# Batch 0 of an attention block on eight cores: the last v chunk staged under tile 6, both first u chunks of batch 1 under tile 7

**Trace summary.** How to read it: one execution, slowest core, us unless ns; L and a number is a source line. 1 busy time by engine, 2 the same in 40 slices (tenths; PEclk the granted TensorE clock), 3 DMA queues, 4 the chain that set the end, 5 groups by cost and what they waited for, 6 DMA issues and landing times.

```text
span 243.9 us, 3178 instructions; the slowest of 8 cores (242.2 to 243.9 us)
## 1 busy us (share of the span) xinstructions
PE 237.4 (97%) x1191; PEld 200.0 (82%) x1191; DVE 177.3 (73%) x279; ACT 136.7 (56%) x182; POOL 69.1 (28%) x61
## 2 busy tenths in 40 slices
PE   7999899989999999999999999999999999999995
PEld 5688688867888888888888888888888888888994
DVE  2699879787999567677998657677778655959611
ACT  2087649967465294567465295567555556575300
POOL 2031699304029960022028960022022000000000
PEclk9999999999999999999999999999999999999999
DMA  7962306848803707345642807345652828083141
GB/s 182 281 191 51 127 0 129 190 87 249 204 5 56 205 0 158 103 81 178 129 131 43 215 1 150 111 82 177 129 132 36 215 48 217 5 187 108 51 129 43
DMA packets 17076, 29.38 MB, mean 120 GB/s; under 512 B 4002, under 2 KB 4260, under 8 KB 17060
## 3 DMA queue, kind: packets, MB, share of 16 engines
q1 hardware_dynamic: 17056, 29.17, 48.4%
q10 hardware_dynamic: 4, 0.00, 0.0%
HBM read 9.24 MB, written 4.19 MB: 55 GB/s over the span
## 4 chain that ended last, share of the span: by engine, by line
PE 83%; DVE 8%; DMA 5%; SPq 1%; issue 1%; ACT 0%; ACTq 0%
PE scores L562 28%; PE sums L590 11%; PE sums L591 10%; PE sums L592 10%; DMA front<-in_x 3%; PE stage L529 2%; DMA pt_raw<-blocks 2%; PE stage L531 2%; PE stage L530 2%; PE scores L549 2%; PE stage L516 2%; PE stage L518 2%; PE stage L517 2%; DVE local L867 2%; PE scores L553 1%
## 5 line engine op out<-in xcount | busy, mean ns | idle before, releaser
L762 ACT ACTIVATE probs<-scores,neg_max 128x1024 f32<-128x1024 f32 x32 | 35.6, 1112 | 36.9 <-DVE neg_max L1003 36.7
L998 DVE STREAM_TRANSPOSE blocks<-probs 128x1024 f32<-128x1024 f32 x30 | 37.2, 1240 | 14.9 <-ACT probs L769 14.9
L1003 DVE TENSOR_REDUCE neg_max<-scores 128x1 f32<-128x1024 f32 x32 | 38.9, 1214 | 11.5 <-PE scores L562 10.4
L590 PE MATMUL sums<-pt_hi,v_hi 128*128 128x512 f32 x112 | 44.3, 396 | 0.9 <-DVE pt_lo L987 0.9
L591 PE MATMUL sums<-pt_lo,v_hi 128*128 128x512 f32 x112 | 43.8, 391 | 0.0
L592 PE MATMUL sums<-pt_hi,v_lo 128*128 128x512 f32 x112 | 43.6, 390 | 0.0
L987 DVE TENSOR_TENSOR pt_lo<-pt_raw,pt_hi 128x1024 fp32r<-128x1024 f32 x28 | 34.9, 1245 | 11.8 <-ACT pt_hi L753 11.7
L1224 POOL TENSOR_TENSOR u_lo<-u_sum,u_hi 128x512 fp32r<-128x512 f32 x14 | 18.5, 1321 | 82.8 <-ACT u_hi L731 82.7
L769 ACT ACTIVATE probs<-probs,row_inv 128x1024 f32<-128x1024 f32 x31 | 35.7, 1152 | 8.7 <-DVE row_inv L1008 8.7
L753 ACT ACTIVATE pt_hi<-pt_raw 128x1024 fp32r<-128x1024 f32 x28 | 29.2, 1050 | 14.6 <-issue 9.8
L562 PE MATMUL scores<-z_hi,u_hi 128*128 128x512 f32 x112 | 34.7, 391 | 0.0
(11 more groups left out here) (147 smaller groups left out, 373.2 us busy)
## 6 DMA issues: line engine op xcount, KB each, us to landing
pt_raw<-blocks SPq DMA_DIRECT2D x60, 256.0 KB, 4.7
resid<-in_x SPq DMA_DIRECT2D x8, 512.0 KB, 5.8
out<-resid SPq DMA_DIRECT2D x7, 512.0 KB, 5.4
front<-in_x SPq DMA_DIRECT2D x4, 512.0 KB, 8.6
front<-in_x SPq DMA_DIRECT2D x2, 1024.0 KB, 6.5
out<-resid SPq DMA_DIRECT2D x4, 128.0 KB, 2.0
wq_sb<-in_L_conv_Wq SPq DMA_DIRECT2D x1, 256.0 KB, 6.0
wk_sb<-in_L_conv_Wk SPq DMA_DIRECT2D x1, 256.0 KB, 6.9
```

Source lines behind the costliest of these rows:

```text
L590: pe.matmul(sums[:, c, :], v_hi[:, t, w], pt_hi[:, slot, j, :], start=(t == 0), stop=False)
L762: act.activation(probs[:, s % 2, :].rearrange("p (q t r) -> p q t r", q=QUADS, r=Q32) if by_move else probs[:, s % 2, :], scores[s % 2][:] ...
L998: dve.transpose(blocks[:, slot, :, :, at], probs[:, s % 2, :].rearrange("p (q t r) -> p q t r", q=QUADS, r=Q32)).then_inc(turned, 1)
L1003: dve.tensor_reduce(neg_max[:, s % 2:s % 2 + 1], scores[s % 2][:], AX.X, ALU.max, negate=True).then_inc(max_done, 1)
```

**Timings so far.**

| | before |
|---|---|
| device time, median of 2 runs | 245.95 us (245.8 to 246.1) |
| time of the profiled execution | 245.7 us |
| its span, slowest core (core 2) | 243.9 us |
| spans of the 8 cores | 242.2 to 243.9 us |
| TensorE matmuls busy | 237.4 us, 97% |
| VectorE busy | 177.3 us, 73% |
| ScalarE busy | 136.7 us, 56% |
| GpSimd busy | 69.1 us, 28% |
| share of TensorE in the chain that ended last | 83% |
| share of VectorE, of DMA in that chain | 8%, 5% |

**Task.**

```python
def _L0_conv_ref(x, Wq, bq, Wk, bk, Wv, bv, rel_h, rel_w):      # x: 32, 256, 32, 32
    q = jnp.einsum('oc,bcn->bon', Wq, xf) + bq[None, :, None]
    k = jnp.einsum('oc,bcn->bon', Wk, xf) + bk[None, :, None]
    v = jnp.einsum('oc,bcn->bon', Wv, xf) + bv[None, :, None]
    content_content = jnp.einsum('bci,bcj->bij', q, k)
    rel = (rel_h + rel_w).reshape(c, n)
    content_position = jnp.einsum('cp,bcj->bpj', rel, q)
    attention = jax.nn.softmax(content_content + content_position, axis=-1)
    out = jnp.einsum('bcj,bij->bci', v, attention)
    return out.reshape(b, c, w, h)
...
    # _gn: group normalisation, 16 groups
    x = x + _L0_conv_ref(_gn(x), L0_conv_Wq, L0_conv_bq, L0_conv_Wk, L0_conv_bk, L0_conv_Wv, L0_conv_bv, L0_conv_rel_h, L0_conv_rel_w)
```

**Modification.** The last v chunk of batch 0 goes from the slot of tile 4 to that of tile 6, the first u chunk of batch 1 from tile 6 to tile 7, ahead of the second, which stays. ScalarE and VectorE read them at other places in their lists. The order of the uses of the two banks stays v 3 of batch 0, u 0 and u 1 of batch 1, so v 3 and u 1 share a bank.

```diff
 SLOTS = {
-    "first": {0: [("mean", 0), ("u", 2), ("u", 3)], 1: [("var", 0)], 2: [], 3: [], 4: [("v", 3)], 5: [], 6: [("u", 0)],
-              7: [("u", 1)]},
+    "first": {0: [("mean", 0), ("u", 2), ("u", 3)], 1: [("var", 0)], 2: [], 3: [], 4: [], 5: [], 6: [("v", 3)],
+              7: [("u", 0), ("u", 1)]},
@@ scalar, batch 0
                 normalise(0, s)
                 if s == 6:
+                    v_high(0, 3)
+                if s == 7:
                     u_high(1, 0)
-                if s == 7:
                     u_high(1, 1)
...
                 if s == 4:
                     z_high(1, 1)
-                if s == 5:
-                    v_high(0, 3)
@@ vector, first_batch
                 row_max(0, 6)
-                v_low(0, 3)
                 turn(0, 5)
                 turned_low(0, 5)
                 invert(0, 6)
+                turned_low(0, 6)
+                row_max(0, 7)
+                v_low(0, 3)
+                turn(0, 6)
                 u_add(1, 0)
-                row_max(0, 7)
-                turned_low(0, 6)
+                invert(0, 7)
                 u_add(1, 1)
-                turn(0, 6)
-                invert(0, 7)
                 turn(0, 7)
                 turned_low(0, 7)
```

**After the run.** Run time went up by 2.6%.

| | before | after |
|---|---|---|
| device time, median | 245.89 us (245.59 to 246.2, 8 runs) | 252.35 us |
| ratio after to before | | 1.0264 (95% interval 1.025 to 1.0279) |
| profiled execution: time, span of the slowest core | 245.7, 243.9 us | 252.0, 250.2 us |
| spans of the 8 cores | 242.2 to 243.9 us | 248.1 to 250.2 us |
| mean granted clock of the cores | 0.998 to 1.000 | 0.985 to 0.993 |

The kernel became slower by 6.46 us. Runs in which one die was slowed as a whole, which happens to this kernel before and after, are left out of the ratio; without them the times after are 251.94 to 253.12 us (8 runs).

A forecast was written before the change was run, and what follows sets the result against it. TensorE, its matmuls busy for 97% of the span, was taken to bound the kernel. 245.95 + 4.8 us for the later value product gave 250.75; a clock fall of 1 to 2.5 us led to 252.3 us, range 250.2 to 254.2.

The forecast's parts named there:

- the wait and its releaser: Late in batch 0, TensorE was to wait before u 1 of batch 1 until `v_low` had read v 3.
- TensorE stands idle for some 5.5 us: Between u 0, over by about 51.7 us, and u 1 of batch 1, TensorE was to wait for `v_low`.
- `v_low` over at 57.2 us: In VectorE's list, second `turned_low` until about 55.4, row maximum until about 56.6, `v_low` until about 57.2 us.
- The loss without the clock: First value product 5.0 us later, less some 0.2 from small later waits: 4.8 us added to 245.95.
- The clock: After the idle time TensorE's clock should fall, with some microseconds of matmuls at half rate: 1 to 2.5 us more.
- The value product at about 58.6 us: Six matmuls of u 1, 0.23 us apart, were to put the first value product 5.0 us later than 53.60.
- The way to end not slower: VectorE and ScalarE, free of the v chunk in tiles 5 and 6, bring `v_low` by 51 us; time about 246 us.

**Why the prediction was right.**

The main cause of the slowdown is that the last v chunk of batch 0 was read too late: `v_low`, VectorE's read of it, stood behind both `pt_lo` and the row maximum of tile 7, and u 1 of batch 1 needs the bank that it frees. TensorE, whose matmuls fill 96% of the span and which has no idle time later to make up for it, stood still for 4.2 us on the slowest core, and ran its next matmuls at half the clock. With `v_high` and `v_low` alone put ahead of the first `pt_hi` and `pt_lo` the kernel took 246.91 us against 246.35, where the changed one took 252.35 against 245.89. With the old slots alone put back, and the late `v_low` kept, it took 253.21 us against 246.35: the move of the chunks in TensorE's list didn't bring the loss.

- The forecast was 252.3 us (250.2 to 254.2) and slower; the time was 252.35. The direction, the wait and its releaser were forecast, and the total came out nearly exact, but by luck: two terms were off in opposite directions.
- The step "TensorE stands idle for some 5.5 us" was mis-sized. It was 4.2 us on the slowest core and 3.8 to 4.2 on all eight. The prediction assumed that the blocks would land as before and so had `v_low` over at 57.2 us, taken from core 2 of the kernel before, on which the first `pt_hi` started at 51.14 us. In the changed kernel the blocks landed earlier, that `pt_hi` started at 49.83 us on core 2, and `v_low` was over at 55.91, 1.3 us ahead of the forecast. From there on the list ran as forecast: 6.06 us from the start of `pt_hi` to the end of `v_low`, both forecast (57.2 less 51.14) and, within 0.02 us, measured.
- The loss without the clock was put at 4.8 us. With the wait filled by 16 matmuls of zeros, which kept the clock at full speed, the kernel took 250.39 us against 246.35, a loss of 4.0 us (3.1 to 4.8).
- The clock was put at 1 to 2.5 us, 1.5 in the sum. It was about 2.4 us, which is 6.46 less 4.0 (1.7 to 3.4 by the interval of the run with the filled wait): on the slowest core eleven matmuls started 0.43 us apart in place of 0.23. What was missed is that the slowest of eight cores ends the kernel: in the profile after, cores 6 and 7 stay at the lower level for longer (mean clock 0.985 and 0.986 against 0.991 to 0.993), and those two had the longest spans. In all eight runs behind the ratio the slowest core was one with a mean clock of 0.984 to 0.986. The Trainium skill, "TensorE: Matmul & The Clock Gate", part 1, gives 426.7 ns between the starts of matmuls 512 wide in the lower state and about 216 ns in the full one; the trace agrees at the lower level (0.43 us) and shows 0.227 us at the full one in this kernel, where the measurement decides.
- "The value product at about 58.6 us" came true on core 2 (58.69), but by another sum: TensorE started u 1 1.2 us earlier than forecast and then ran it at half speed.
- The way to end not slower, that VectorE and ScalarE run far enough ahead for `v_low` to come by 51 us, did not come about: blocks still had to land before the first `pt_hi`, and `v_low` came behind it. With `v_low` placed ahead of that landing it was over at 50.85 us.
- Not forecast: 0.4 us that TensorE waits before the scores of tile 6 for an exponential, since the v chunk no longer stands under tile 4. The kernel with `v_high` and `v_low` early has it too, and with the old slots put back it is gone. Whether it has a share in the rest of 0.56 us stays open, since the 0.95 us that core 2 had waited for the first `pt_lo` is gone in return.

**What to carry to other kernels.**

When chunks go through two banks in turn, look at the time at which a bank's last reader is done and not only at the time at which the bank is written: here, moving a chunk next to the one that follows it in the same bank left no room for a reader that stands late in another engine's list. Put the reads of a bank, on every engine that reads it, ahead of operations that wait for a DMA, if the data are there; here this held up no `pt_lo` and was worth 5.9 us (6.46 less 0.56, by the medians). And price a stall of TensorE with what follows it: here 4.0 us of loss brought some 2.4 more through the clock, on the core that decides the time.

**What the runs showed that had not been expected.**

The clock's fall had very different costs on cores with nearly the same wait. In the profile after, cores 2 and 7 waited 4.0 and 4.2 us; the lower level covered 8 matmuls on one and 11 on the other, and 7 to 12 over all eight cores. The fall came at different places: on core 2 the clock was still 0.99 from 54 to 56 us, on core 7 only 0.62, and it was given back at about 59.4 and 61.3 us. On cores 3 and 5 it even fell after work had come back. On core 3, whose wait of 4.1 us ended at 54.93 us, the first four starts are 0.34, 0.23, 0.23 and 0.23 us apart and the next eight 0.42 to 0.43; the granted clock is 0.98 from 55 to 56 us and 0.50 from 56 to 57. So a full clock on the first matmuls behind a stall did not mean that the stall was free: core 3 lost 1.7 us like core 2.

The blocks of tiles 2 and 3 landed earlier with the v chunk under tile 6. From the start of the transposition of tile 3 to the first `pt_hi` it took 8.8 to 9.7 us on the eight cores before, and 8.4 to 9.9 with the old slots and the new orders, over 8.8 on six of the eight; with the new slots it took 8.2 to 8.6 us in the changed kernel, 8.4 to 8.6 with the early `v_low` and 8.3 to 8.7 with the filled wait. It goes with the place of the chunk in TensorE's list; why, was not tested.
